# Stores of the last stage issued from ScalarE's queue instead of SyncE's

### Which function is being tuned?

```python
sums = jax.ops.segment_sum(edge_attr, src, num_segments=n)
v_e = sums / jnp.maximum(cnt, 1.0)[:, None]
out = jnp.concatenate([x, v_e, u[batch]], axis=1)          # batch is all zeros
for W, b, g, bt in ((W0, b0, g0, bt0), (W1, b1, g1, bt1), (W2, b2, g2, bt2)):
    out = jax.nn.relu(out @ W.T + b)
    out = (out - mean(out, 0)) * rsqrt(var(out, 0) + 1e-5) * g + bt
result = (x + out - m) / sqrt(v + 1e-5)                     # m, v of each row of x + out
```

### What was edited?

All stores of the last stage leave SyncE's queue. ScalarE issues the store of half q - 7 at the end of its step q, after a wait for the semaphore that says the half is written. SyncE is left with the reloads, under the same waits as before. ScalarE's loop is split in two, since the rows in DRAM are addressed in two groups. The final wait for all stores stays on SyncE.

```diff
-            def store(q, s, k=None):
-                applied(sp, (q, s % 2))
-                sp.dma_start(rows_of(o_full, o_last, q, k), zcol(q)[0:np_(q), :]).then_inc(out_w[s], 16)
-
             sp.wait_ge(hT_done, NH)
             for q in range(PER):
                 load_x2(q, q)
 
-            def move(q, s, k=None):
-                if not (isinstance(q, int) and q + PER >= NH):
-                    load_x2(q + PER, s, k)
-                if not (isinstance(q, int) and q < BEHIND):
-                    store(q - BEHIND, (s - BEHIND) % PER, k)
+            def more(q, s, k=None):
+                load_x2(q + PER, s, k)
...
-                with sp.Fori(k * NBF // PER + 3, (k + 1) * NBF // PER - 1) as it:
+                with sp.Fori(k * NBF // PER + 1 - k, (k + 1) * NBF // PER - 1) as it:
                     for s in range(PER):
-                        move(it * PER + s, s, k)
...
+                        more(it * PER + s, s, k)
+            for q in range(NHF - PER, NH - PER):
+                more(q, q % PER)
...
-            halves(act, final, peel=2, per=BANKS)
-            for q in range(NH, NH + 6):
-                final(q, q % BANKS)
+            def store(q, s, k=None):
+                applied(act, (q, s % 2))
+                act.dma_start(rows_of(o_full, o_last, q, k), zcol(q)[0:np_(q), :]).then_inc(out_w[s], 16)
+
+            def step(q, s, k=None):
+                final(q, s)
+                if not (isinstance(q, int) and q < BEHIND):
+                    store(q - BEHIND, (s - BEHIND) % PER, k)
+
+            for k in range(2):
+                for q in range(k * NBF, k * NBF + (2 - k) * BANKS):
+                    step(q, q % BANKS)
+                with act.Fori(k * NBF // BANKS + 2 - k, (k + 1) * NBF // BANKS - k) as it:
+                    for s in range(BANKS):
+                        step(it * BANKS + s, s, k)
+            for q in range(NHF - BANKS, NH + BEHIND):
+                if q < NH + 6:
+                    final(q, q % BANKS)
+                store(q - BEHIND, (q - BEHIND) % PER)
```

More of the change, by code:

```diff
@@ L264, in zcol, with rows_of @@
             return h[:, bass.ds((q - PER) * HC, HC)]
+        def rows_of(full, last, q, k):
+            if isinstance(q, int):
+                return last[:, q % 2, :] if q >= NHF else full[:, q // NBF, q % NBF, :]
+            return full[:, k, bass.ds(q - k * NBF, 1), :]
         def halves(eng, step, peel=1, per=PER):
@@ L409, in _ @@
             sp.dma_start(tabr[:, 0, P:2 * P], W2).then_inc(w12_in, 16)
[L412 to L415, removed]
             def load_x2(q, s, k=None):
@@ L431, in _ @@
                 load_x2(q, q)
-            def move(q, s, k=None):
-                if not (isinstance(q, int) and q + PER >= NH):
-                    load_x2(q + PER, s, k)
-                if not (isinstance(q, int) and q < BEHIND):
-                    store(q - BEHIND, (s - BEHIND) % PER, k)
-            for k in range(2):
-                for q in range(k * NBF, k * NBF + 3 * PER):
-                    move(q, q % PER)
-                with sp.Fori(k * NBF // PER + 3, (k + 1) * NBF // PER - 1) as it:
-                    for s in range(PER):
-                        move(it * PER + s, s, k)
[L445 to L451, removed]
+            def more(q, s, k=None):
+                load_x2(q + PER, s, k)
+            for k in range(2):
+                if k == 0:
+                    for q in range(PER):
+                        more(q, q)
+                else:
+                    for q in range(NBF - PER, NBF):
+                        more(q, q % PER)
+                with sp.Fori(k * NBF // PER + 1 - k, (k + 1) * NBF // PER - 1) as it:
+                    for s in range(PER):
+                        more(it * PER + s, s, k)
+            for q in range(NHF - PER, NH - PER):
+                more(q, q % PER)
             for s in range(PER):
```

### What does the profiler show before the change?

The page is one execution under the profiler, slowest core; times in us unless marked ns, Lnnn a source line. Parts: engine busy times, 40 slices in busy tenths (PEclk is TensorE's granted clock), DMA queues, the critical chain, the costliest instruction groups (busy, mean ns, idle before and its releaser), DMA issues.

```text
span 956.3 us, 20719 instructions
## 1 busy us (share of the span) xinstructions
PE 799.4 (84%) x4792; PEld 583.4 (61%) x4792; DVE 706.7 (74%) x2239; ACT 569.4 (60%) x1155; POOL 358.2 (37%) x677
## 2 busy tenths in 40 slices
PE   4989999899888009999999969997999788888871
PEld 1226888668877009999999954443444466656550
DVE  6999999793000007999999967886788689999982
ACT  0004444335655006888888847775777588889872
POOL 4113777777777632333333310000000044444441
PEclk9999999998989558999999979998999899999995
DMA  8896444445743116666666620000000079999881
GB/s 330 356 408 215 151 152 151 127 142 164 227 148 113 41 36 184 196 198 196 196 195 195 192 76 0 0 0 1 0 0 0 23 243 291 308 292 301 289 280 74
DMA packets 71629, 155.23 MB, mean 162 GB/s; under 512 B 11189, under 2 KB 11711, under 8 KB 71592
## 3 DMA queue, kind: packets, MB, share of 16 engines
q1 hardware_dynamic: 60392, 115.95, 39.2%
q0 software_dynamic: 11200, 38.83, 10.7%
HBM read 90.32 MB, written 64.39 MB: 162 GB/s over the span
## 4 chain that ended last, share of the span: by engine, by line
PE 50%; POOL 15%; DVE 10%; issue 9%; DMA 9%; ACT 3%; SPq 2%; ACTq 0%; DVEq 0%; POOLq 0%
PE ps L1221 18%; POOL edge_table L475 15%; PE ps L1158 9%; DMA h<-in_x 7%; PE ps L1146 4%; PE ps L1170 4%; DVE junk L803 3%; PE ps L1233 3%; PE ps L1241 3%; PE ps L1138 2%; DMA xr<-in_x 1%; DVE ohl L799 1%; DVE ohh L798 1%; ACT h L720 1%; PE ps L1031 1%
## 5 line engine op out<-in xcount | busy, mean ns | idle before, releaser
L475 POOL DMA_INDIRECT edge_table<-rows,posI x200 | 197.6, 988 | 102.4 <-issue 101.1
L908 DVE BATCH_NORM_STATS2 stats<-h (+1 forms) x288 | 198.2, 689 | 39.1 <-ACT h L695 39.1
L888 DVE TENSOR_TENSOR oneh<-lo_row,tabr 128x512 f32<-128x512 f32 (+1 forms) x98 | 93.2, 952 | 135.5 <-DMA tabr<-edge_table 125.3
L1221 PE MATMUL ps<-h,oneh 128*128 (+1 forms) x384 | 169.2, 604 | 0.9 <-DVE bias L942 0.9
L695 ACT ACTIVATE h<-ps,bias 128x512 f32 (+1 forms) x192 | 131.9, 687 | 42.5 <-PE ps L1221 42.4
L1158 PE MATMUL ps<-tabr,oneh 128*128 128x128 f32 (+1 forms) x784 | 106.8, 280 | 47.0 <-DVE oneh L888 47.0
L1221 PEld LDWEIGHTS ps<-h,oneh 128*128 128x128 f32 x384 | 74.3, 194 | 94.3 <-issue 93.2
L1158 PEld LDWEIGHTS ps<-tabr,oneh 128*128 128x128 f32 (+1 forms) x784 | 97.3, 195 | 47.2 <-DVE oneh L888 47.2
L803 DVE CUSTOM_DVE_ANT_0 junk<-ohh,ps 128x392 bf16<-128x392 bf16 (+1 forms) x200 | 110.6, 553 | 11.6 <-PE ps L1063 11.4
L504 POOL TENSOR_TENSOR xr<-h,xr 128x512 f32<-128x512 f32 x48 | 61.8, 1287 | 148.6 <-ACT xr L658 148.6
L1241 PEld LDWEIGHTS ps<-ident,stage 128*128 128x128 f32 (+1 forms) x592 | 79.3, 195 | 41.1 <-issue 30.6
(11 more groups left out here) (139 smaller groups left out, 1371.1 us busy)
## 6 DMA issues: line engine op xcount, KB each, us to landing
xr<-in_x SPq DMA_DIRECT2D x100, 256.0 KB, 4.2
edge_table<-zero POOLq DMA_DIRECT2D x28, 903.0 KB, 18.9
tabr<-edge_table SPq DMA_DIRECT2D x98, 258.0 KB, 2.9
h<-in_x SPq DMA_DIRECT2D x92, 256.0 KB, 3.9
out<-h SPq DMA_DIRECT2D x92, 256.0 KB, 4.1
er<-in_edge_attr SPq DMA_DIRECT2D x24, 512.0 KB, 4.2
edge_table<-rows,posI POOLq DMA_INDIRECT x200
out<-xr SPq DMA_DIRECT2D x4, 256.0 KB, 4.8
```

The costliest lines, as they stand in the source:

```text
L475: pool.indirect_dma_start(out=table[:, :], out_offset=bass.IndirectOffsetOnAxis(ap=posI[0:p, t:t + 1], axis=0), in_=rows[0:p, r_, i, :], i ...
L888: nc.vector.tensor_tensor(oneh[:, s % 2, :].rearrange("p (i e) -> p i e", i=HT)[:, :, 0:pn], lo1_row[:, 0:pn].unsqueeze(1).to_broadcast([P ...
L908: nc.vector.bn_stats(dst, hcol(q)).then_inc(stl[l], 1)
L1221: nc.tensor.matmul(ps[:, s, 0:HT * pn], W, hcol(q), start=True, stop=True).then_inc(mm[l], 1)
```

### How long did it take before?

| what | value |
|---|---|
| time, median of 3 runs | 959.78 us (955.08 to 963.05) |
| span of the profiled execution | 956.3 us |
| busy over the whole span | PE 84%, DVE 74%, ACT 60%, POOL 37% |
| DMA over the span | mean 162 GB/s |
| reload of x in the last stage (`h<-in_x`, SyncE's queue) | 92 issues of 256 KB, median 3.9 us from issue to landing |
| store of the result (`out<-h`, SyncE's queue) | 92 issues of 256 KB, median 4.1 us from issue to landing |

### What was predicted before the run?

The prediction took DMA engines (share 0.93), VectorE and ScalarE as almost full, with SyncE's queue in the chain of waits. From 959.8 us it took off 4 us for earlier reloads, most added issues hidden: 956 us, range 943 to 981.

### Did it help?

Change in run time: +0.4%.

| | before | after |
|---|---|---|
| time, median of 20 runs each | 956.18 us (952.01 to 963.05) | 959.77 us (956.36 to 963.29) |
| ratio after / before | | 1.004, 95% interval 1.0023 to 1.0057 |
| span of the profiled execution | 956.3 us | 961.2 us |
| reload of x: median from issue to landing | 3.9 us | 4.2 us |
| store: median from issue to landing | 4.1 us | 4.2 us |

The account below looks back on a forecast made before the run.

Parts of the forecast that it names:

- the case with the highest chance: Whole kernel: the time changes by less than 1% either way, chance 0.52; faster by over 1% had 0.19, slower 0.29.
- The sign: Whole kernel: forecast to get faster, 959.8 - 4 = 956 us.
- Fewer things ahead of the reloads may also shorten the end: End of the kernel: with fewer things ahead of the reloads it may get shorter; no size given.
- The sum: Whole kernel: 959.8 us before, less 4 us, makes 956 us.
- the store held a reload back by 0.57 us per loop: Loop of about 14 us for eight halves: SyncE's store between two reloads delays the second by 0.57 us.
- TensorE waits 4.57 us for this reload: Same loop: TensorE was said to wait 4.57 us for the second reload, issued at 837.02.
- half of 12 x 0.57 us would be gained, 3 to 4 us: Some 12 loops over 98 halves: about 7 us could go, half of it taken as gain, 3 to 4 us.
- ScalarE hides most of the issues and a little leaks: ScalarE, each half: one added issue of 0.35 us, mostly hidden behind its work; a little delays the next normalise.
- The alternative of 20 us lost on ScalarE: ScalarE can't hide the issues: 20 us over in a stretch of 160 us, kernel about 981 us; no chance of its own.

### Why was the prediction right or wrong?

The main cause: at the end of the stage the last two reloads of x, 106 partitions each, run on two of the 16 DMA engines (between 932 and 938 us, while they are awaited, the DMA share is 0.13, at 51 GB/s), and stores that ScalarE's queue issues meanwhile run beside them there; in SyncE's one queue the later stores stood behind. From the issue of the first to the landing of the second the pair took 15.5 us instead of 12.1 us. With only the stores of the end moved to ScalarE the kernel took 1.0032 times the time before; with only those given back to SyncE 0.9994 times; the whole change 1.004 times.

- **That the change is worth less than 1% either way, the case with the highest chance: right.** The sign was wrong: 4 us less was forecast, 4 us more was measured.
- **"Fewer things ahead of the reloads may also shorten the end": this step failed.** The sum had no term for the end, and this sentence gave it the wrong sign; the end cost 4.0 us (44.3 us from the 89th normalise to the end before, 48.3 us after). The end was judged by what stands ahead of a reload in its queue, and not by what else its DMA engines are given. What was moved to another queue did not go away but came beside the reload, on two engines that had no room. The last reload took 13.87 us instead of 10.25 us, and as little else was left to work on, it went to the end of the kernel. The figure of 10.25 us against a median of 3.9 us stood in the chain of waits of before and wasn't weighed in the forecast.
- **That the store held a reload back by 0.57 us per loop: right in mechanism, and gone after the change.** From VectorE's addition to the second reload it was 2.40 us before and 1.90 us after, in the mean. But that TensorE waits 4.57 us for this reload is a misreading: 4.57 us is the time from issue to landing, and TensorE stood idle for 1.55 us of it. The store's 0.57 us fits in there, so this doesn't change the sum.
- **That half of 12 x 0.57 us would be gained, 3 to 4 us: mis-sized.** The reload that went out 0.5 us earlier took 0.35 us longer to land (4.68 us instead of 4.33 us), beside DMA engines at a share of 0.93 before and after. That leaves 0.15 us per loop; the eight loops between the 25th and the 89th normalise make 1.2 us of it. The profiles of the two kernels show 113.42 us before and 111.69 us after for these 64 halves, 1.7 us gained; over all seven profiles the mean gain there is 2.7 us (three with these stores on SyncE, four on ScalarE), so the 1.2 us is on the low side. With the end put back as it was, the whole kernel gained 0.06%, within -0.11% and 0.24%: at most 2.3 us, and the times don't tell this gain from none.
- **That ScalarE hides most of the issues and a little leaks: right.** Its idle time between 770 and 930 us stayed at 19 us (19.2 and 19.3), and an issue of 0.34 us was seen to run while a normalise was still at work, ahead of four writes that stand before it in the program. What leaked is 0.9 us in five places, where a normalise started late behind a store's issue. The alternative of 20 us lost on ScalarE did not come.

What stays open: that the pieces of the two queues take turns on those two engines is worked out, not seen. Five stores with 0.64 us each on an engine make 3.2 us, beside a measured 3.4 us, but no view shows one engine's queue. The Trainium skill (DMA: Bandwidth & Descriptors, section "Issuing engines are not separate DMA queues") says that transfers issued by different engines run on the same 16 DMA engines and interleave. The runs agree with it, the two reloads taking 10.5, 12.1 and 15.5 us by what was issued beside them and from where. Open is also why a reload takes longer once the stores have a queue of their own: because it starts earlier on DMA engines that are nearly full, or because the stores then run beside it. And the steady gain is not shown for the whole stage. With the stores on SyncE and on ScalarE, the profiles show 56.5 to 57.2 us against 54.9 to 55.6 us from the 25th to the 57th normalise, but 56.9 to 58.7 us against 56.5 to 57.4 us from there to the 89th, and 42.2 to 43.9 us against 41.9 to 44.0 us up to the 25th, where nothing can be read.

### What carries over to other kernels?

Moving the stores to another queue freed the reloads' order of issue but took no work off the DMA engines. When you move a transfer, ask what it will now run beside, above all where a transfer lies on a few DMA engines, as the one of 106 partitions did here, and the end of the kernel hangs on it. A last, partial tile deserves its own look in the chain of waits; cutting its reload into 96 and 10 partitions was worth 0.75% here, about twice what the change under study moved. And count the landing and not the issue: of a reload's earlier start of 0.5 us, 0.35 us were paid back as a longer way to its landing. Last, the time of a transfer in the chain of waits is not the idle time of the engine that needs it (4.57 us against 1.55 us); read both.

### What did the runs show of the hardware?

A DMA issue in ScalarE's queue took its sequencer 0.34 us in the median, as it did SyncE's, and cost its engine almost nothing: the sequencer had gone past a normalise and four writes, and some 90 issues left 0.9 us of idle time in five places. A full reload or store of 128 partitions landed in about 4 us at a DMA share of 0.9, while in the changed kernel the first one of 106 partitions took some 10.5 us (issued at 923.1 us, awaited until 933.77 us), and 5.1 us when it was cut into 96 and 10.
